# A transformer layer on eight cores: raw weight pieces in new places, up rounding ahead, early attention steps

**Trace summary.** How to read it: one execution, slowest core, us unless ns; L and a number is a source line. 1 busy time by engine, 2 the same in 40 slices (tenths; PEclk the granted TensorE clock), 3 DMA queues, 4 the chain that set the end, 5 groups by cost and what they waited for, 6 DMA issues and landing times.

```text
span 1682.2 us, 23256 instructions; the slowest of 8 cores (1670.8 to 1682.2 us)
## 1 busy us (share of the span) xinstructions
PE 1480.4 (88%) x7235; PEld 693.0 (41%) x7286; DVE 846.3 (50%) x1291; ACT 732.6 (44%) x854; POOL 164.4 (10%) x486
## 2 busy tenths in 40 slices
PE   2005478599999999999999999999999999999997
PEld 1002133244444444444444444444444444444443
DVE  3575667434444444444455545444555555554531
ACT  3565556423344444444344444444444434444421
POOL 0000100101111111111111010011111111010000
PEclk9999788799999999999999999999999999999999
DMA  9895699524344333333333344444443433334412
GB/s 301 287 308 184 208 278 293 170 53 83 84 84 85 86 86 84 73 76 83 90 74 79 80 85 94 94 95 96 96 88 81 87 81 85 83 82 90 83 45 50
DMA packets 303607, 195.32 MB, mean 116 GB/s; under 512 B 277632, under 2 KB 277632, under 8 KB 298496
## 3 DMA queue, kind: packets, MB, share of 16 engines
q1 hardware_dynamic: 303488, 193.84, 45.8%
HBM read 108.59 MB, written 17.30 MB: 75 GB/s over the span
## 4 chain that ended last, share of the span: by engine, by line
PE 82%; DMA 5%; ACT 3%; DVE 3%; SPq 3%; issue 3%; DVEq 1%; POOLq 0%; POOL 0%; ACTq 0%
PE pb L508 25%; PE pb L492 25%; PE pb L494 25%; PE pb L419 2%; DMA sraw<-wg 2%; PE pb L462 2%; SPq L1059 2%; PE pb L444 1%; DMA sraw<-wu 1%; DMA sraw<-wd 1%; PE pb L522 1%; SPq L1086 1%; DVEq L721 1%; DMA kv<-wd 1%; ACT wg8x L889 1%
## 5 line engine op out<-in xcount | busy, mean ns | idle before, releaser
L492 PE MATMUL pb<-wg8x,xqT_sb 128*128 128x512 fp8e4 x2048 | 786.2, 384 | 26.8 <-DVE wu L722 21.3
L494 PE MATMUL pb<-wu,xqT_sb 128*128 128x512 fp8e4 x2048 | 785.8, 384 | 0.0
L508 PE MATMUL pb<-wd,hqT_a 128*128 128x512 fp8e4 x1920 | 431.2, 381 | 15.5 <-DVE wd L722 15.5
L670 DVE SCALAR_TENSOR_TENSOR h_sb<-pb,small,g_sb 128x512 f32<-128x512 f32 x256 | 192.0, 750 | 424.4 <-ACT g_sb L859 424.3
L859 ACT ACTIVATE g_sb<-pb,small 128x512 f32<-128x512 f32 x256 | 175.5, 686 | 488.5 <-PE pb L494 488.2
L492 PEld LDWEIGHTS pb<-wg8x,xqT_sb 128*128 128x128 bf16 x2048 | 202.2, 99 | 269.8 <-issue 41.2
L494 PEld LDWEIGHTS pb<-wu,xqT_sb 128*128 128x128 bf16 x2048 | 202.2, 99 | 239.1 <-issue 10.7
L508 PEld LDWEIGHTS pb<-wd,hqT_a 128*128 128x128 bf16 x1920 | 187.4, 98 | 238.9 <-issue 21.6
L673 DVE TENSOR_REDUCE small<-h_sb 128x1 f32<-128x512 f32 x256 | 175.5, 685 | 26.9
L866 ACT ACTIVATE hq<-h_sb,small 128x2048 int16<-128x2048 f32 x64 | 127.3, 1990 | 4.7 <-POOL small L988 4.7
L691 DVE SCALAR_TENSOR_TENSOR x_sb<-pb,small,x_sb 128x1024 f32<-128x1024 f32 x30 | 38.5, 1284 | 147.4 <-PE pb L508 147.4
(11 more groups left out here) (125 smaller groups left out, 1005.2 us busy)
## 6 DMA issues: line engine op xcount, KB each, us to landing
x_sb<-x SPq DMA_DIRECT2D x64, 512.0 KB, 4.3
sraw<-wd SPq DMA_DIRECT2D x44, 512.0 KB, 8.4
sraw<-wu SPq DMA_DIRECT2D x18, 1024.0 KB, 9.8
y<-x_sb SPq DMA_DIRECT2D x30, 512.0 KB, 3.3
sraw<-wg SPq DMA_DIRECT2D x12, 1024.0 KB, 31.5
kv<-wd SPq DMA_DIRECT2D x20, 512.0 KB, 6.2
wg8x<-wg SPq DMA_DIRECT2D x4, 1024.0 KB, 17.9
pt_p<-wa SPq DMA_DIRECT2D x1, 1024.0 KB, 8.4
```

What stands on the lines that cost most here:

```text
L492: e.matmul(pb[n % 2][:, 0:512], xqT[t % 2][:, k * 128:(k + 1) * 128], wg8x[:, w0:w0 + 512], start=(k == 0), stop=(k == 7))
L494: inst = e.matmul(pb[n % 2][:, 512:1024], xqT[t % 2][:, k * 128:(k + 1) * 128], wu8[:, w0:w0 + 512], start=(k == 0), stop=(k == 7))
L508: inst = e.matmul(pb[2][:, half * 512:(half + 1) * 512], hqT(j)[:, k * 128:(k + 1) * 128], wd8[:, k * D + half * 512: k * D + (half + 1) * ...
L670: e.scalar_tensor_tensor(hc, pb[n % 2][:, 512:1024], c1u[t % 2], g_s[n % 2], ALU.mult, ALU.mult).then_inc(sem["st"], 1)
```

**Timings so far.**

| | before |
|---|---|
| time, median of 3 (range) | 1684.77 us (1681.83 to 1687.33) |
| the profiled execution, its time / span of its slowest core | 1683.79 us / 1682.2 us |
| busy: PE, DVE, ACT | 88%, 50%, 44% of the span |
| HBM read | 108.59 MB |
| TensorE busy, first 16 of 40 slices of 42 us | 2005478599999999 |

**Computes.**

```python
def _weight_quant(w):
    scale = 1.0 / jnp.clip(jnp.mean(jnp.abs(w)), 1e-05)
    wq = jnp.clip(jnp.round(w * scale), -1.0, 1.0) / scale
    return w + jax.lax.stop_gradient(wq - w)
def _act_quant(x):
    scale = 127.0 / jnp.clip(jnp.max(jnp.abs(x), axis=-1, keepdims=True), 1e-05)
    xq = jnp.clip(jnp.round(x * scale), -128.0, 127.0) / scale
    return x + jax.lax.stop_gradient(xq - x)
def _bitlinear(x, w):
    return jnp.einsum('bsi,oi->bso', _act_quant(x), _weight_quant(w))
...
x = x + attention(layernorm(x))          # Q, K, V: 1024 -> 128; causal softmax; out: 128 -> 1024
n = layernorm(x)
x = x + _bitlinear(silu(_bitlinear(n, w_gate)) * _bitlinear(n, w_up), w_down)   # inner size 4096
```

**Patch.** Gate pieces get other places: the first four go to S0 to S3, three go to G1 to G3 and the last to T1; G0 is no longer used. The order in which up pieces are summed, their places and what each load waits for change with that, and so does the set of five up pieces that are loaded twice (3, 7, 11, 14, 15 instead of 11 to 15). Up pieces are rounded two slots further ahead of the matmuls that read them, sums and rounds of down get other slots, and 18 instead of 19 pieces are issued ahead of the first wait. In the rounds up to 1 (those of the gate and up matmuls of tiles 0 and 1, and before) most attention steps move one to three slots forward (`EARLY`); `LATE` keeps the slots of before for all later rounds. The sums, rounds and matmuls stay the same in number.

```diff
-UP_ORDER = [8, 9, 10, 11, 12, 13, 14, 15, 4, 5, 6, 7, 0, 1, 2, 3]
-GATE_AT = ["G0", "G1", "G2", "G3"] + ["S%d" % i for i in range(12)]
-UP_AT = {8: "T0", 9: "T1", 10: "T2", 11: "S0", 12: "S1", 13: "S2", 14: "S3", 15: "S0",
-         4: "S4", 5: "S5", 6: "S6", 7: "S7", 0: "S8", 1: "S9", 2: "S10", 3: "S11"}
-UP_AGAIN = {11: "S3", 12: "S10", 13: "S11", 14: "S4", 15: "S5"}
-UP_STREAMED = (11, 12, 13, 14, 15)
-DOWN_SUM_AT = [("S6a", "S6b", "S7a", "S7b", "T2a", "T2b", "S4a", "S4b", "S5a", "S5b")[q % 10] for q in range(32)]
+UP_ORDER = [2, 10, 3, 7, 11, 14, 15, 5, 6, 12, 13, 4, 9, 0, 1, 8]
+GATE_AT = ["S0", "S1", "S2", "S3", "G1", "S4", "S5", "S6", "G2", "S7", "S8", "S9", "G3", "S10", "S11", "T1"]
+UP_AT = {2: "T0", 10: "T2", 3: "S0", 7: "S1", 11: "S2", 14: "S3", 15: "S0", 5: "S4", 6: "S5", 12: "S6", 13: "S7",
+         4: "S8", 9: "S9", 0: "S10", 1: "S11", 8: "T1"}
+UP_AGAIN = {3: "S1", 7: "S2", 11: "S3", 14: "S10", 15: "S11"}
+UP_AGAIN_PRED = {3: ("ua", UP_ORDER.index(7)), 7: ("ua", UP_ORDER.index(11)), 11: ("ua", UP_ORDER.index(14)),
+                 14: ("uq", 0), 15: ("uq", 1)}
+UP_STREAMED = (3, 7, 11, 14, 15)
+DOWN_SUM_AT = [("S4a", "S4b", "S5a", "S5b", "T2a", "T2b", "S6a", "S6b", "S7a", "S7b")[q % 10] for q in range(32)]
...
-    for i in range(11):
-        put(-1, "w", ("gq", 5 + i), ("ua", i))
-    for i in range(11, 16):
+    for i in range(5):
+        put(-1, "w", ("ua", i), ("gq", 5 + 2 * i), ("gq", 6 + 2 * i))
+    put(-1, "w", ("ua", 5), ("gq", 15))
+    for i in range(6, 16):
         put(-1, "w", ("ua", i))
     put(-1, "w", ("ut", 0), ("uq", 0), ("uq", 1))
-    for k in range(7):
-        put(0, "c%d" % k, ("uq", 2 * k + 2), ("uq", 2 * k + 3))
-    seq = [(0, "c5"), (0, "c6"), (0, "c7")] + [(0, "d%d" % (i // 2)) for i in range(8)]
-    seq += [(1, "c%d" % (i // 2)) for i in range(16)] + [(1, "d0")] * 5
-    for q, (it, s) in enumerate(seq):
-        put(it, s, ("da", q))
+    for p, k in zip(range(2, 16), (0, 0, 0, 0, 1, 1, 2, 2, 3, 3, 4, 4, 5, 5)):
+        put(0, "c%d" % k, ("uq", p))
+    q = 0
+    for it, n in ((0, (0, 0, 0, 0, 1, 2, 2, 2, 1, 1, 1, 1)), (1, (2, 2, 3, 2, 2, 3, 2, 2, 3))):
+        for sl, k in zip(SLOTS, n):
+            for _ in range(k):
+                put(it, sl, ("da", q))
+                q += 1
     put(1, "d0", ("dt", 0))
-    seq = [(1, "d%d" % (1 + i // 2)) for i in range(6)] + [(2, "c%d" % (i // 2)) for i in range(16)]
-    seq += [(2, "d0")] * 2 + [(2, "d1")] * 4 + [(2, "d2")] * 4
-    for q, (it, s) in enumerate(seq):
-        put(it, s, ("dq", q))
+    q = 0
+    for it, n in ((1, (0, 0, 0, 0, 0, 0, 0, 0, 0, 1, 1, 1)), (2, (2, 2, 2, 3, 2, 2, 2, 3, 3, 4, 4))):
+        for sl, k in zip(SLOTS, n):
+            for _ in range(k):
+                put(it, sl, ("dq", q))
+                q += 1
+    assert q == 32
...
+EARLY = {"l": "c0", "av1": "c0", "av2": "c0", "qkv": "c2", "o": "c2", "wo": "c3", "qk": "c4", "s0": "c5", "p": "c7",
+         "x": "d0", "lev": "c1", "oc": "c1", "oev": "c3", "qev": "c3", "x1": "c4", "qkev": "c5", "xc": "c5", "xm": "c6",
+         "xr": "c0", "e0": "c6", "xq": "c7", "xb": "c7", "pev": "d0", "xev": "d0"}
+LATE = {"l": "c1", "av1": "c1", "av2": "c2", "qkv": "c3", "o": "c4", "wo": "c5", "qk": "c5", "s0": "c7", "p": "d1",
+        "x": "d3", "lev": "c1", "oc": "c3", "oev": "c4", "qev": "c4", "x1": "c6", "qkev": "c5", "xc": "c7", "xm": "c7",
+        "xr": "c2", "e0": "d0", "xq": "d1", "xb": "d1", "pev": "d2", "xev": "d3"}
+def at_slot(step, it, s):
+    return (EARLY if it <= 1 else LATE)[step] == s
...
-                if s == "c1":
-                    if has_q and ("l", qt) in TR:
-                        ln_transpose(qt)
-                    if has_a:
-                        attend(at, (0, 1))
-                elif s == "c2" and has_a:
+                if at_slot("l", it, s) and has_q and ("l", qt) in TR:
+                    ln_transpose(qt)
+                if at_slot("av1", it, s) and has_a:
+                    attend(at, (0, 1))
+                if at_slot("av2", it, s) and has_a:
                     attend(at, (2, 3))
-                elif s == "c3" and has_q:
+                if at_slot("qkv", it, s) and has_q:
                     qkv(qt)
                     projected += 1
-                elif s == "c4" and has_a and ("o", at) in TR:
+                if at_slot("o", it, s) and has_a and ("o", at) in TR:
                     o_transpose(at)
-                elif s == "c5":
-                    if has_a:
-                        project(at)
-                        wos += 1
-                    if has_q and ("qk", qt) in TR:
-                        qk_transpose(qt)
-                elif s == "c7" and has_q:
+                if at_slot("wo", it, s) and has_a:
+                    project(at)
+                    wos += 1
+                if at_slot("qk", it, s) and has_q and ("qk", qt) in TR:
+                    qk_transpose(qt)
+                if at_slot("s0", it, s) and has_q:
                     scores(qt, 0)
-                if s == "d0" and it == 1:
-                    acc_free()
-                    total(2, pb[2][:, 0:1])
+                if at_slot("p", it, s) and s[0] == "c" and has_q and ("p", qt) in TR:
+                    p_transpose(qt)
                 if s[0] == "d":
                     tiles = down_of(it)
                     if tiles:
                         down(tiles[0], c)
                     if c < 3 and has_q and nb(qt) > c + 1:
                         scores(qt, c + 1)
-                    if c == 1 and has_q and ("p", qt) in TR:
+                    if at_slot("p", it, s) and has_q and ("p", qt) in TR:
                         p_transpose(qt)
-                    if c == 3 and has_a and ("x", at) in TR:
+                    if at_slot("x", it, s) and has_a and ("x", at) in TR:
                         x_transpose(at)
...
-            if kind == "gq" and i >= 1:
-                e.wait_ge(sem["wq"], (i - 1) // 4 + 1)
-            if kind == "uq" and i >= 12:
-                e.wait_ge(sem["wq"], 16 + 12)
+            if kind == "gq" and i >= 5:
+                e.wait_ge(sem["wq"], (i - 1) // 4 * 4 + 1)
+            if kind == "uq" and i >= 4:
+                e.wait_ge(sem["wq"], 16 + i // 4 * 4)
...
-                if UP_AT[p][0] == "T":
+                if UP_AT[p] in ("T0", "T2"):
                     return None
-                return ("ua", UP_ORDER.index(11)) if p == 15 else ("gq", GATE_AT.index(UP_AT[p]))
+                return ("ua", UP_ORDER.index(3)) if p == 15 else ("gq", GATE_AT.index(UP_AT[p]))
             if kind == "uq":
-                return {11: ("ua", UP_ORDER.index(14)), 12: ("uq", 2), 13: ("uq", 3), 14: ("uq", 4),
-                        15: ("uq", 5)}[i]
+                return UP_AGAIN_PRED[i]
             if kind == "da" and i < 10:
-                return ("uq", {"S6": 6, "S7": 7, "T2": 10, "S4": 14, "S5": 15}[DOWN_SUM_AT[i][:2]])
+                return ("uq", {"S4": 5, "S5": 6, "T2": 10, "S6": 12, "S7": 13}[DOWN_SUM_AT[i][:2]])
...
-            if kind == "ua" and w_at(kind, i) in ("T1", "T2"):
+            if kind in ("ga", "ua") and w_at(kind, i) in ("T1", "T2"):
...
-                e.wait_ge(sem["wq"], 16 + 9)
+                e.wait_ge(sem["wq"], 16 + 3)
...
-        for n in range(7, 19):
+        for n in range(7, 18):
             load(*loads[n])
         x_load(3)
-        sent = 19
+        sent = 18
```

More of the change, by code:

```diff
@@ L568, in tensor_prog @@
                         scores(qt, c + 1)
-                    if c == 1 and has_q and ("p", qt) in TR:
+                    if at_slot("p", it, s) and has_q and ("p", qt) in TR:
                         p_transpose(qt)
-                    if c == 3 and has_a and ("x", at) in TR:
+                    if at_slot("x", it, s) and has_a and ("x", at) in TR:
                         x_transpose(at)
+                if s == "d0" and it == 1:
+                    acc_free()
+                    total(2, pb[2][:, 0:1])
             if down_of(it):
@@ L740, in vector_prog @@
                     output(it - 2)
+                if at_slot("pev", it, s) and ("p", qt) in TR:
+                    evacuate(("p", qt), [(PT[0][:, 0:128 * (qt + 1)], trb[:, 0:128 * (qt + 1)])])
                 if s[0] == "c" and c >= 1 and has_f:
@@ L744, in vector_prog @@
                     h_to_bf16(it - 1, c - 1)
-                if s == "c1" and ("l", qt) in TR:
+                if s == "d0" and has_f:
+                    h_chunk(ft, 7)
+                if at_slot("xev", it, s) and s == "d0" and ("x", at) in TR:
+                    evacuate(("x", at), [(xqT[at % 2], trb)])
+                if s == "d0" and has_f:
+                    h_max(ft)
+                if at_slot("lev", it, s) and ("l", qt) in TR:
                     evacuate(("l", qt), [(ln1T, trb)])
-                elif s == "c3" and has_a:
+                if at_slot("oc", it, s) and has_a:
                     combine(at)
-                elif s == "c4" and ("o", at) in TR:
```

(38 more changed lines are left out.)

**Forecast.** The change acts on the first 330 us or so; afterwards TensorE is saturated and earlier arrival moves the end one for one. Gains of 6, 10 and 6 us, 22, less about 5, leave 17: 1668 us, range 1650 to 1684.

**Outcome.** Run time stayed within half a per cent, down by 0.43%.

| | before | changed |
|---|---|---|
| time, median of 6 runs each | 1683.67 us | 1677.11 us |
| ratio of the times, 95% interval | | 0.9957 [0.9943, 0.9971] |
| the profiled execution, its time / span of its slowest core | 1683.79 / 1682.2 us | 1676.59 / 1675.1 us |
| busy: PE, DVE, ACT | 88%, 50%, 44% | 88%, 51%, 44% |
| first 8 slices of PE, tenths | 20054785 | 20066775 |

The change is faster by 0.43%, that is by 7 us of the 1684. The forecast was 17 us.

A forecast was written before the change was run, and what follows sets the result against it.

The forecast's parts named there:

- The first term: Loads at 80 to 90 us: filling the dip to 128 GB/s brings the last up sum some 6 us earlier.
- The second term: Tile 0: rounding further ahead removes half, 10 us, of TensorE's 21.3 us of waits for rounded up pieces.
- The third term: Between tile 0's last activation and tile 1's first matmul: attention steps two slots earlier fill 6 us of 13 us.
- The return of about 5 us in the down stream: Down weights, loaded twice, still must stream and be rounded on busy engines, giving back about 5 us of the gains.
- The strongest counter-case: Down stream after 200 us limits; bunched c0 rounds delay silu and attention; about 1690 us; slower given 0.10.

**Why the prediction had the right direction and two and a half times the gain.**

The forecast added three gains of 6, 10 and 6 us, took off 5, and came to 17 us. Only the second of the three was there; the first and the third, 12 of the 22 us, brought nothing that shows.

- **The main cause of the measured outcome is the up rounding set further ahead.** Put alone into the kernel before, it took 1670.3 us against 1681.8 us of before beside it, a ratio of 0.9935 [0.9915, 0.9954]; the whole change has 0.9957 [0.9943, 0.9971]. Before, the rounds that chunk k+1 needs stood on VectorE behind the h chunk k-1 (the product of silu and up), which waits for the silu of k-1, so TensorE stopped in most chunks of tile 0: 21.3 us of waiting, against 6.1 us with the rounds ahead, all of it for the very first pieces. Tile 0 with the gap after it shrank from 69.0 us (138.75 to 207.76) to 54.0 us (139.33 to 193.35).
- **The first term, 6 us from filling the hole in the loads at 80 to 90 us, failed.** The hole mostly moved forward: 302 GB/s stand there for 128, but 159 for 247 from 70 to 80 us, and 284 for 279 from 70 to 130 us. The up mean, before which no up piece can be rounded, came only 2.3 us earlier. In both kernels the last up piece goes into the place of the last gate piece, so it is issued when that one is rounded, at 115.86 us after and at 118.05 us before, and its load of 11.2 us and its sum follow in either case. From 72 to 120 us ScalarE's waits for up pieces fell from 7.5 to 2.4 us, but its waits for VectorE's gate rounds rose from 1.5 to 8.4 us: gate pieces 4, 8 and 12 now lie raw where the rounded pieces after them go and must be rounded before those, while in the kernel before only pieces 0 to 3, which are rounded first, lay there. The prediction had no term for these waits. At the start of tile 1 even the 2.3 us show no gain: the kernel with old places and only the rounding ahead has its up mean at 132.7 us and starts tile 1 at 193.4 us, the changed kernel with its attention steps put back late has them at 130.0 and 194.1 us.
- **The second term, 10 us of waiting saved by rounding ahead, was right in mechanism and too small, because it counted the waits alone.** Alone the rounding brought tile 1 forward by 14.4 us, from 207.76 to 193.35 us. From its first matmul to its last h chunk tile 0 took 56.65 us before and 41.67 us with the rounds ahead. Of the 15.0 us between, 7.8 are idle time of TensorE: the waits for rounded pieces are 15.2 us shorter, but 5.5 us of waits for h chunks are new. The other 7.2 us are busy time, for the same number of matmuls at a granted clock of 1.00 instead of 0.85 (last section). I had halved the waits because ScalarE and VectorE have the same rounds to do; they had the room: VectorE was busy 4.4 to 9.5 us of each 10 from 150 to 190 us before, and 8.4 to 9.7 us from 150 to 180 us with the rounds ahead.
- **The third term, 6 us from the attention steps two slots earlier, failed too, and most plainly.** I read the gap of 13 us between the last silu of tile 0 and the first matmul of tile 1 as idle time to be filled. It was filled, to 3.8 us; but the same work on ScalarE and VectorE now stands in the chunks of tile 0. The last silu comes at 189.2 us, where the same kernel with the steps put back late has it at 183.1 us, and tile 1 starts at 193.0 against 194.1 us. With the steps late the changed kernel took 1674.0 us, 0.9952 [0.9934, 0.9969], no slower than with them early, and its down mean came 4.3 us earlier. The early steps in the kernel before took 1689.0 us, slower by 0.39% [0.23%, 0.55%], but there the reload of x, moved forward with them, held the load queue for 43.2 us, so that this is not the cost of the steps alone.
- **The return of about 5 us in the down stream was of the right kind.** From tile 1's start to the last down group (the matmuls that wait for the last rounded down pieces) the changed kernel loses 6.7 us of its lead of 14.8 us. Part of it goes before the down mean: with the rounding ahead alone it is ready at 235.9 us, with the whole change at 240.8 us. In the changed kernel the two last down sums start at 238.0 us on VectorE, in program order behind an h chunk whose silu stood behind the early exponential. That order alone does not explain it: with the steps late only in the round of tile 1 the down mean was ready at 240.4 us, no earlier.
- **What stays open.** From the down mean to the last down group it took 73.3 us before, 75.6 us in the change, 78.1 us in the change with late steps, 74.8 us with the rounding ahead alone. Putting back the slots of the down rounds alone (1676.9 us) or rearranging the places of the second loads alone (1678.8 us) changed nothing beyond the intervals. That the new places cost something by themselves is suggested by 1674.0 us (new places, rounding ahead) beside 1670.3 us (old places, rounding ahead), whose intervals overlap; it is not shown. One candidate is in the diff: ScalarE's up rounds wait for VectorE's from piece 4 on, in the kernel before only from piece 12 on. From 132 to 196 us these waits are 11.4 us with the new places and late steps, 3.0 us with the old places and the rounding ahead. No run takes this wait out alone.
- **The strongest counter-case was half seen.** I had feared that bunched rounds in the first slot would hold up silu and the attention steps. In the changed kernel they held up the first silu by some 2 us (its matmuls end at 142.4 us, the rounds ahead of it at 144.7); the early attention steps held up the last one by 6.1 us.

**What to carry to other kernels.**

When a matmul waits for operands that another engine prepares in program order, look whether the preparation stands behind work that depends on the matmul before; moving it ahead of that work breaks the loop, and two lines did here what a rearrangement of the whole prologue did not better. An idle gap at the end of a tile on one engine is worth filling only if the engines that do the filling are idle too: measure the start of the next tile, not the length of the gap. Before counting a hole in the loads as time, find which event issues the last load of the phase, and time that one. When a step is moved forward in a queue that works in order, look at what it waits for: everything behind it waits too, 43.2 us in one run here.

**What the runs showed of the hardware.**

The waits in tile 0 cost twice. In the kernel before, TensorE waits 3.57 us for a rounded piece, and after the wait most of the chunk's matmuls of 512 columns start 0.43 us apart, and 0.22 us apart only near its end (TensorE's timeline, then the chain, of the kernel before):

```profile
152.86 0.59 PE L492 MATMUL pb<-wg8x,xqT_sb 128*128 128x512 fp8e4 x1 [3.57 <-DVE wu L722]
```

```profile
154.30 0.43 PE pb L494
...
158.72 0.22 PE pb L492
```

The granted clock of the window 150 to 160 us is 0.66 there, a mixture of the 1.2 and the 2.4 GHz level. Over tile 0, from its first matmul to its last h chunk, it is 0.85 in the kernel before (first line) and 1.00, the level of 2.4 GHz, with the rounding ahead (second line); the same 153 matmuls take 40.8 us of busy time in the one and 33.6 us in the other (busy us of PE, PEld, DVE, ACT, POOL; granted clock, DMA share, GB/s):

```profile
138.75:195.40 56.65, 40.83 (x153) 16.51 (x154) 36.00 (x42) 28.84 (x29) 2.73 (x6) 0.85 0.55 177
...
139.33:181.00 41.67, 33.61 (x153) 14.89 (x154) 35.65 (x42) 28.76 (x29) 0.70 (x3) 1.00 0.76 245
```

I had counted the waits alone. The Trainium skill, "TensorE: Matmul & The Clock Gate", section "Wait — 56ns, not 53.3ns?", gives 426.7 ns and 215.7 ns from start to start for 512 columns at the two levels; the traces agree, with 0.43 and 0.22 us.
